# Norms of the last attention's context rows on GpSimd, maxima of cross attention issued between the two halves' scores, and an earlier wait for its first maximum

## The chip, the cores and the metric

One Trainium2 chip, all 8 cores. Each core handles 128 of the 1,024 tokens and repeats the work on keys and values that all tokens share; nothing is exchanged between cores. The metric is the device time of the slowest core in microseconds. Engines are named as in the profile: PE is TensorE, PEld its weight loads, DVE is VectorE, ACT is ScalarE, POOL is GpSimd, SP is SyncE (here a DMA queue).

## The reference

Two blocks, three attentions, one after the other. `x` is 1024 x 128, the context 6404 x 128, 16 heads of 8 dimensions.

```python
# block 1
m = silu(cond) @ ada_w + ada_b                  # shift, scale, gate twice
h = layer_norm(x) * (1 + scale_msa) + shift_msa
q, k, v = split(h @ qkv_w + qkv_b)
x = x + gate_msa * (mha(q, k, v) @ self_o_w + self_o_b)          # "own", 1024 keys
h = layer_norm(x, norm2_g, norm2_b)
k, v = split(context @ kv_w + kv_b)
x = x + mha(h @ q_w + q_b, k, v) @ cross_o_w + cross_o_b         # "cross", 6404 keys
h = layer_norm(x) * (1 + scale_mlp) + shift_mlp
x = x + gate_mlp * (gelu(h @ mlp_w1 + mlp_b1) @ mlp_w2 + mlp_b2)
# block 2
q = ada_ln(x, cond) @ Wq + bq
k, v = split(ada_ln(context, cond) @ Wkv + bkv)
x = x + mha(q, k, v) @ Wp + bp                                   # "last", 6404 keys
# mha: softmax(q k^T / sqrt(8)) v per head; ada_ln: layer norm, then scale and shift
```

All in float32. The keys of "last" come from the layer norm of the context rows (`ada_ln(context)`), which does not depend on the tokens, so it can be done beside the two attentions before it.

## The kernel before, in words

**Numbers.** Queries and keys are cut into three bfloat16 parts each, and a matmul over 51 rows (six blocks of 8 dimensions and three rows for the maximum) gives scores with float32 accuracy. Two heads form a pair: half 0 lies in rows 0 to 50, half 1 in rows 64 to 114 of the array.

**Attention, in three passes per pair.** `attend` runs 8 pairs. A *maximum event* (L1015) multiplies one half's queries with 512 keys (two times 512 for pair 0) and DVE reduces the result to one number per token (`max_part`, L779). When all keys are through, DVE reduces once more to `neg_max`, cuts it into three bfloat16 parts (`cut_maxima`, L798 to L805) and a *turn event* (L995) transposes these into the queries (L772, L773), so that the scores come out with the maximum taken off. A *batch* is four tiles of 128 keys: `scores` (L1031) makes eight score matmuls, keys by tokens, four tiles by two halves, ACT takes exponentials of all in one instruction (L595), and `sum_values` (L1047) multiplies them with the values, four tiles side by side in four column groups. Cross and last attention have 13 batches per pair, 104 in all, and 26 maximum events and a turn per pair.

**Order.** Every engine has its own instruction list, written out by hand. PE in batch g: one event, the scores of batch g + 1, further events but one, the work beside, the last event, the value product of batch g. `events_upto(g)` says how many events may be done by batch g; about two per batch. An event e waits until DVE has freed the bank of event e - 2 (`max_free`); scores of batch g wait for the exponentials of batch g - 2; a value product waits for its exponentials.

**Work beside.** The keys and values of "last" are made 512 context rows at a time (13 chunks). The first two (`HEAD`) are prepared beside own attention and projected between own and cross attention; the other 11 lie beside cross attention, one per 8 batches (`STEP`): chunk k has its row statistics on DVE in batches 8k to 8k + 3 (L686), the variances in batch 8k + 4 (L696, L699), whose inverse root GpSimd takes (`root`, L466), the norms on DVE tile by tile in batches 8k + 6 to 8k + 9 (`normalise_chunk`, L708), the transpose on PE in batch 8k + 11 (`turn_rows`, L933), keys in 8k + 13 (L951) and values in 8k + 17 (L961). ACT evacuates each; GpSimd cuts the keys into parts (L490 to L494).

**Start of cross attention.** The keys of "cross" go to DRAM in parts and come back to the SBUF ring by SP's queue: first the columns below 5120 (`CUT`) of pairs 0 to 3 (`cut_loaded`), later the rest (`pair_loaded`), when the last keys are stored. On GpSimd, behind the last store, stand two roots for the chunks of `HEAD`, memsets of pads and of ones (L453, L328 to L333), and the root of the token norm (L466, one column), which the cross queries wait for. Pairs 0 and 1 of cross and last use queries padded with zeros over all 128 rows (`padded_queries`), so that their maxima use the whole height of the array.

## Time and profile before

| | us |
|---|---|
| median of 3 runs (lowest, highest) | 512.39 (511.3, 515.17) |
| the profiled execution, its time | 514.07 |
| its span on the slowest core (core 6) | 512.2 |
| spans of all cores | 502.3 to 512.2 |
| busy: PE, DVE, ACT, POOL | 422.5, 385.6, 303.8, 98.7 |
| own attention's first maximum to its last value product (core 6) | 48.8 to 105.7 |
| cross attention, first maximum to last value product | 119.9 to 320.1 |
| last attention, the same | 339.1 to 506.0 |

The profile is of one execution, on its slowest core. Busy time of PE includes that of matmuls in flight; idle time named for an engine is what it waited for. Times in the rows are microseconds from the start of the span.

### The profile page before, as it was taken

Reading aid. Unit: us, or ns where it says so; the run is one execution under the profiler, and the core shown is the slowest. Engines: PE = TensorE matmul, PEld = TensorE weight load, DVE = VectorE, ACT = ScalarE, POOL = GpSimd, SP = SyncE. Lnnn points to the kernel's source line nnn. Section 1 sums busy time; section 2 is a strip of 40 time slices with the busy share of each in tenths; the row PEclk is TensorE's granted clock in tenths of the full one; section 3 lists DMA queues with packets and bytes.
Section 4 is the critical chain, followed back from the end, with each engine's and each line's share of the span. In section 5 each row is a group of like instructions: output and inputs, shape, how many; then the busy total and the mean of one; then the engine's idle time right before and its main releaser. Section 6 shows DMA issues by size and latency. Waiting matters only on the chain.

```text
span 512.2 us, 11224 instructions; the slowest of 8 cores (502.3 to 512.2 us)
## 1 busy us (share of the span) xinstructions
PE 422.5 (82%) x4541; PEld 201.9 (39%) x4550; DVE 385.6 (75%) x905; ACT 303.8 (59%) x385; POOL 98.7 (19%) x144
## 2 busy tenths in 40 slices
PE   6566199846789989999999989454999999999895
PEld 5354044423323444444444433321234444444432
DVE  5758569737899988899899850358799999999800
ACT  1346056633446767777677789231367677677674
POOL 4922045540400233321232221000000000000000
PEclk9868589976889999999999999668799999999988
DMA  8179923993303517727211003993024642600000
GB/s 226 47 197 246 191 66 101 181 198 74 106 1 70 102 33 118 141 60 136 65 52 43 32 32 65 140 149 50 2 37 63 97 65 35 97 2 3 1 1 6
DMA packets 16683, 42.69 MB, mean 83 GB/s; under 512 B 3756, under 2 KB 10032, under 8 KB 14944
## 3 DMA queue, kind: packets, MB, share of 16 engines
q1 hardware_dynamic: 15224, 37.06, 37.8%
q0 software_dynamic: 1408, 4.92, 3.7%
q8 instruction: 36, 0.59, 0.5%
q14 instruction: 15, 0.12, 0.1%
HBM read 31.28 MB, written 10.69 MB: 82 GB/s over the span
## 4 chain that ended last, share of the span: by engine, by line
PE 50%; DVE 31%; DMA 8%; issue 5%; ACT 4%; SPq 2%; POOL 0%; POOLq 0%; ACTq 0%
DVE max_part L779 19%; PE ps L1047 17%; PE ps L1015 14%; PE ps L1031 9%; PE ps L951 4%; DMA keys<-own_k_parts 3%; ACT probs L595 3%; DMA cross_k_parts<-kp 2%; DVE xh L708 2%; DVE kp L745 2%; PE ps L961 2%; SPq L387 2%; PE ps L933 2%; DVE stats L686 1%; DVE max_parts L798 1%
## 5 line engine op out<-in xcount | busy, mean ns | idle before, releaser
L779 DVE TENSOR_REDUCE max_part<-ps 128x1 f32<-128x512 f32 (+2 forms) x422 | 279.0, 696 | 39.3 <-PE ps L1015 34.8
L595 ACT ACTIVATE probs<-ps 128x1024 f32<-128x1024 f32 (+1 forms) x224 | 224.6, 1009 | 117.7 <-PE ps L1031 115.1
L1047 PE MATMUL ps<-probs,last_values 128*17 128x256 f32 x816 | 67.0, 395 | 2.0 <-ACT probs L595 1.5
L1047 PE MATMUL ps<-probs,cross_values 128*17 128x256 f32 x816 | 65.7, 387 | 1.6 <-ACT probs L595 1.5
L1015 PE MATMUL ps<-keys,cross_queries 51*128 51x512 bf16 (+1 forms) x156 | 56.8, 378 | 4.0 <-DVE max_part L779 3.2
L1015 PE MATMUL ps<-keys,last_queries 51*128 51x512 bf16 (+1 forms) x156 | 56.8, 378 | 1.4 <-DVE max_part L779 1.3
L1031 PE MATMUL ps<-last_queries,keys 51*128 51x128 bf16 x816 | 56.5, 223 | 1.5 <-issue 0.7
L1031 PE MATMUL ps<-cross_queries,keys 51*128 51x128 bf16 x816 | 55.9, 220 | 1.0 <-DVE max_part L779 0.5
L1015 PE MATMUL ps<-keys,padded_queries 128*128 128x512 bf16 (+1 forms) x95 | 36.4, 438 | 15.4 <-DVE max_part L779 8.3
L1031 PEld LDWEIGHTS ps<-last_queries,keys 51*128 51x128 bf16 x816 | 37.0, 96 | 12.5 <-issue 9.4
L1031 PEld LDWEIGHTS ps<-cross_queries,keys 51*128 51x128 bf16 x816 | 36.7, 95 | 11.4 <-issue 8.9
L466 POOL TENSOR_TENSOR rstd<-mv,minus_half 128x4 f32<-128x4 f32 (+2 forms) x19 | 17.3, 914 | 123.4 <-DVE mv L699 123.4
L490 POOL TENSOR_TENSOR kr<-kf,kp 128x512 f32<-128x512 f32 (+1 forms) x19 | 21.0, 1106 | 86.1 <-ACT kp L547 86.1
L813 DVE TENSOR_REDUCE num<-ps 128x16 f32<-128x64 f32 x24 | 4.2, 214 | 43.9 <-PE ps L1058 43.8
L539 ACT ACTIVATE kf<-ps,cols 128x512 f32<-128x512 f32 (+1 forms) x28 | 18.9, 674 | 27.8 <-PE ps L951 18.0
L1015 PEld LDWEIGHTS ps<-keys,cross_queries 51*128 51x128 bf16 x156 | 14.4, 92 | 50.1 <-DVE max_part L779 30.6
L1015 PEld LDWEIGHTS ps<-keys,last_queries 51*128 51x128 bf16 x156 | 14.4, 93 | 39.9 <-DVE max_part L779 33.0
L1015 PEld LDWEIGHTS ps<-keys,padded_queries 128*128 128x128 bf16 x104 | 9.2, 102 | 41.1 <-DVE max_part L779 31.6
L708 DVE TENSOR_SCALAR xh<-nat,mv,rstd 128x128 f32<-128x128 f32 (+1 forms) x59 | 24.5, 438 | 0.1
L1047 PEld LDWEIGHTS ps<-probs,last_values 128*17 128x17 f32 x816 | 13.9, 96 | 23.6 <-issue 17.1
L1015 PE MATMUL ps<-keys,own_queries 51*128 51x512 bf16 x32 | 12.7, 462 | 12.5 <-issue 5.0
L1047 PEld LDWEIGHTS ps<-probs,cross_values 128*17 128x17 f32 x816 | 14.0, 95 | 22.8 <-issue 13.6
(130 smaller groups left out, 453.6 us busy)
## 6 DMA issues: line engine op xcount, KB each, us to landing
keys<-last_k_parts SPq DMA_DIRECT2D x48, 200.1 KB, 8.4
keys<-cross_k_parts SPq DMA_DIRECT2D x24, 200.1 KB, 7.2
cross_k_parts<-kp POOLq DMA_DIRECT2D x12, 384.0 KB, 12.4
last_k_parts<-kp SPq DMA_DIRECT2D x12, 384.0 KB, 3.8
keys<-cross_k_parts SPq DMA_DIRECT2D x24, 160.0 KB, 11.4
nat<-in_ctx SPq DMA_DIRECT2D x12, 256.0 KB, 2.9
keys<-own_k_parts SPq DMA_DIRECT2D x48, 32.0 KB, 3.8
last_values<-in_ctx_t SPq DMA_DIRECT2D x1, 1024.0 KB, 7.1
```

Of the source, the lines that this page charges most:

```text
L387: sp.dma_start(ring[n % SLOTS][first:first + 2 * DH, into], rows[s * DH:(s + 2) * DH, h, cols]).then_inc(sem(loaded), 16)
L466: nc.gpsimd.tensor_tensor(rstd[:, slot, 0:tiles], mv[:, slot, 0:tiles, 1], minus_half[:, 0:tiles], ALU.pow).then_inc(sem("roots"), 1)
L490: nc.gpsimd.tensor_tensor(kr[:, i, r], kf[:, i, r], parts(0), ALU.subtract).then_inc(sem("pool_split"), 1)
L539: nc.scalar.activation(kf[:, c.index % 2, 0:c.rows], ps[:, banks(c)[1], 0:c.rows], ACT.Identity, bias=KEYS[c.at.name][1])
L595: nc.scalar.activation(probs[:, g % 2, :, 0:n, :].rearrange("p s t q -> p s (t q)"), src, ACT.Exp, scale=SCALE).then_inc(sem(f"{at.name}_e ...
L708: return nc.vector.tensor_scalar(target, source, mv[0:r, slot, t, 0:1], rstd[0:r, slot, t:t + 1], ALU.subtract, ALU.mult)
L745: link(nc.vector.tensor_copy(parts(1), r))
L779: nc.vector.tensor_reduce(max_part[:, p % 2, half, k:k + 1], src.rearrange("p b n -> p (b n)"), AX_X, ALU.max).then_inc(sem(f"{at.name}_ma ...
L951: nc.tensor.matmul(ps[:, banks(c)[1], 0:c.rows], KEYS[c.at.name][0], source(c)[:, 0:c.rows], start=True, stop=True).then_inc(sem("keyed"), 1)
L1015: last = nc.tensor.matmul(ps[:, bank + k, 0:width], q, ring[n % SLOTS][rows, at.ring_at + c0:at.ring_at + c0 + width], start=True, stop=True)
L1031: last = nc.tensor.matmul(ps[:, S_BANK + 2 * (g % 2) + half, n * P:(n + 1) * P], keys[rows_of(half), at.ring_at + t * P:at.ring_at + (t + ...
L1047: last = nc.tensor.matmul(ps[32 * n:32 * n + VW, O_BANK, 0:2 * P], values[at.name][:, t, p, :], probs[:, g % 2, :, n, :], start=(t < TILES ...
```

## The change

Six edits.

1. The norms of "last" rows leave DVE (`normalise_chunk` for these chunks) and go to GpSimd (`normalise`), behind each root: a subtraction of the mean and a multiplication by the inverse deviation, each over up to four tiles (512 wide), with mean and deviation broadcast along the row. The load of the next rows keeps its place in SP's list (batch 8k + 10).
2. The two casts of `cut_maxima` become reductions over an axis of one element; they write the same numbers.
3. In cross attention the wait for all of a pair's keys (`pair_loaded`) moves, for pairs 0 to 3, from the first maximum event to the one that begins with column 5120.
4. `scores` issues four matmuls of half 0 and then four of half 1, where it took the halves in turn; this holds in all three attentions.
5. In cross attention a batch whose next event is a maximum issues it, the scores of the *other* half, then, if it may, the next maximum (of that other half), then the scores of the first half.
6. Work beside and further events follow, as before.

```diff
--- before.py
+++ after.py
@@ -62,7 +62,7 @@
 PIECES = 8
 PADDED = 2
 
-STEP, NORM_AT, TURN_AT, KEYS_AT, VALUES_AT = 8, 6, 11, 13, 17
+STEP, TURN_AT, KEYS_AT, VALUES_AT = 8, 11, 13, 17
 TOKEN_SLOT = 2
 CTX_LOADS = [0, 2, 5, 9, 13]
 
@@ -183,7 +183,6 @@
         g = STEP * k
         for t in range(len(c.tiles)):
             BESIDE["cross"][g + t].append(("row_statistics", c, t))
-            BESIDE["cross"][g + NORM_AT + t].append(("norm", c, t))
         BESIDE["cross"][g + TILES].append(("statistics", c, 0))
         BESIDE["cross"][g + TURN_AT].append(("turn", c, 0))
         BESIDE["cross"][g + KEYS_AT].append(("keys", c, 0))
@@ -422,7 +421,7 @@
             for c in chunks["last"][HEAD:2 * HEAD]:
                 load_nat(c)
 
-            todo = [(STEP * k + NORM_AT + TILES, load_nat, (c,)) for k, c in enumerate(chunks["last"][2 * HEAD:])]
+            todo = [(STEP * k + TILES + 6, load_nat, (c,)) for k, c in enumerate(chunks["last"][2 * HEAD:])]
             todo += [(0, store_keys, (c,)) for c in chunks["last"][:HEAD]]
             todo += [(STEP * k + KEYS_AT + TILES + 1, store_keys, (c,)) for k, c in enumerate(chunks["last"][HEAD:])]
             todo += [(CROSS.per_pair * (p + 1), load_pair, (CROSS, p + SLOTS)) for p in range(PAIRS - SLOTS)]
@@ -466,6 +465,25 @@
                 nc.gpsimd.tensor_tensor(rstd[:, slot, 0:tiles], mv[:, slot, 0:tiles, 1], minus_half[:, 0:tiles], ALU.pow
                                         ).then_inc(sem("roots"), 1)
 
+            normed = 0
+
+            def normalise(c):
+
+                nonlocal normed
+                i, k = c.index % 2, normed_before(c)
+                pool.wait_ge(sem("roots"), rooted)
+                pool.wait_ge(sem("rows_turned"), k - 1)
+                parts = [(P, 0, c.full)] + ([(c.rows % P, c.full, c.full + 1)] if c.rows % P else [])
+                for r, t0, t1 in parts:
+                    each = lambda v: v.unsqueeze(2).broadcast_to([r, t1 - t0, P])
+                    target = xh[0:r, i, t0:t1, :]
+                    nc.gpsimd.tensor_tensor(target, nat[0:r, i, t0:t1, :], each(mv[0:r, i, t0:t1, 0]), ALU.subtract
+                                            ).then_inc(sem("centred"), 1)
+                    normed += 1
+                    pool.wait_ge(sem("centred"), normed)
+                    last = nc.gpsimd.tensor_tensor(target, target, each(rstd[0:r, i, t0:t1]), ALU.mult)
+                last.then_inc(sem("normalised"), 1)
+
             for c in chunks["own"]:
                 root(c.index % 2, len(c.tiles))
             root(TOKEN_SLOT, 1)
@@ -503,6 +521,7 @@
                                kp[:, c.index % STORES, :, 0:c.rows]).then_inc(stored(c)[0], 16)
             for c in chunks["last"][:HEAD]:
                 root(c.index % 2, len(c.tiles))
+                normalise(c)
 
             pool.wait_ge(sem("own_scored"), OWN.batches)
             for r in ring:
@@ -513,6 +532,7 @@
 
             todo = [(0, split, (c,)) for c in chunks["last"][:HEAD]]
             todo += [(STEP * k + TILES, root, (c.index % 2, len(c.tiles))) for k, c in enumerate(chunks["last"][HEAD:])]
+            todo += [(STEP * k + TILES, normalise, (c,)) for k, c in enumerate(chunks["last"][HEAD:])]
             todo += [(STEP * k + KEYS_AT + 1, split, (c,)) for k, c in enumerate(chunks["last"][HEAD:])]
             for _, work, what in sorted(todo, key=lambda t: t[0]):
                 work(*what)
@@ -795,12 +815,12 @@
 
                 dve.wait_ge(sem(f"{at.name}_max_cut"), 4 * p + j + 1)
                 if j == 0:
-                    nc.vector.tensor_copy(parts(0), neg_max[:, :]).then_inc(sem(f"{at.name}_max_cut"), 1)
+                    nc.vector.tensor_reduce(parts(0), neg_max[:, :].unsqueeze(2), AX_X, ALU.max).then_inc(sem(f"{at.name}_max_cut"), 1)
                 elif j == 1:
                     nc.vector.tensor_tensor(max_rest[:, :], neg_max[:, :], parts(0), ALU.subtract
                                             ).then_inc(sem(f"{at.name}_max_cut"), 1)
                 elif j == 2:
-                    nc.vector.tensor_copy(parts(1), max_rest[:, :]).then_inc(sem(f"{at.name}_max_cut"), 1)
+                    nc.vector.tensor_reduce(parts(1), max_rest[:, :].unsqueeze(2), AX_X, ALU.max).then_inc(sem(f"{at.name}_max_cut"), 1)
                 else:
                     nc.vector.tensor_tensor(parts(2), max_rest[:, :], parts(1), ALU.subtract
                                             ).then_inc(sem(f"{at.name}_max_split"), 1)
@@ -833,8 +853,6 @@
                             chunk_row_statistics(c, t)
                         elif what == "statistics":
                             chunk_statistics(c)
-                        elif what == "norm":
-                            normalise_chunk(c, t)
                         elif what == "finish":
                             finish(at, c)
                 finish(at, PAIRS // 2 - 1)
@@ -907,9 +925,6 @@
             token_queries(CROSS)
             split_queries(CROSS)
             make_base(OUT["cross"][1], None)
-            for c in chunks["last"][:HEAD]:
-                for t in range(len(c.tiles)):
-                    normalise_chunk(c, t)
             attend(CROSS, None)
             token_statistics(1e-6)
             token_normalise().then_inc(sem("mlp_normed"), 1)
@@ -997,11 +1012,14 @@
                     last.then_inc(sem(f"{at.name}_max_scored"), 1)
                     return
                 n = PAIRS * at.index + p
+                late = at is CROSS and p < SLOTS
+                if half == 0 and (CUT // CHUNK in chunks if late else 0 in chunks):
+
+                    pe.wait_ge(sem(f"pair_loaded{n % SLOTS}"), 16 * 6 * (n // SLOTS + 1))
                 if chunks[0] == 0 and half == 0:
-                    pe.wait_ge(sem(f"pair_loaded{n % SLOTS}"), 16 * 6 * (n // SLOTS + 1))
                     if at is OWN and p == 0:
                         pe.wait_ge(sem("ones_loaded"), 16 * 2 * SLOTS)
-                    if at is CROSS and p < SLOTS:
+                    if late:
                         pe.wait_ge(sem(f"cut_loaded{p}"), 16 * 6)
 
                     pe.wait_ge(sem(f"{at.name}_q_placed"), 1 + PLACED.index(next(g for g in PLACED if p in g)))
@@ -1017,22 +1035,27 @@
                                             start=True, stop=True)
                 last.then_inc(sem(f"{at.name}_max_scored"), 1)
 
-            def scores(at, g):
+            def begin_scores(at, g):
+                if g % at.per_pair == 0:
+
+                    pe.wait_ge(sem(f"{at.name}_max_free"), at.turn_at[g // at.per_pair] + 1)
+                if g >= 2:
+
+                    pe.wait_ge(sem(f"{at.name}_exps"), g - 1)
+
+            def half_scores(at, g, half):
                 p = g // at.per_pair
-                if g % at.per_pair == 0:
-
-                    pe.wait_ge(sem(f"{at.name}_max_free"), at.turn_at[p] + 1)
-                if g >= 2:
-
-                    pe.wait_ge(sem(f"{at.name}_exps"), g - 1)
                 keys = ring[(PAIRS * at.index + p) % SLOTS]
                 for n, t in enumerate(at.batch_tiles(g)):
-                    for half in range(2):
-                        last = nc.tensor.matmul(ps[:, S_BANK + 2 * (g % 2) + half, n * P:(n + 1) * P],
-                                                keys[rows_of(half), at.ring_at + t * P:at.ring_at + (t + 1) * P],
-                                                queries[at.name][rows_of(half), p, :],
-                                                start=True, stop=True)
-                last.then_inc(sem(f"{at.name}_scored"), 1)
+                    last = nc.tensor.matmul(ps[:, S_BANK + 2 * (g % 2) + half, n * P:(n + 1) * P],
+                                            keys[rows_of(half), at.ring_at + t * P:at.ring_at + (t + 1) * P],
+                                            queries[at.name][rows_of(half), p, :], start=True, stop=True)
+                return last
+
+            def scores(at, g):
+                begin_scores(at, g)
+                half_scores(at, g, 0)
+                half_scores(at, g, 1).then_inc(sem(f"{at.name}_scored"), 1)
 
             def sum_values(at, g):
                 p = g // at.per_pair
@@ -1088,10 +1111,19 @@
                 finished = 0
                 for g in range(at.batches):
 
-                    events(min(done + 1, at.events_upto(g)))
-                    if g + 1 < at.batches:
-                        scores(at, g + 1)
-                    events(max(done, at.events_upto(g) - 1))
+                    if at is CROSS and g + 1 < at.batches and done < at.events_upto(g) and at.events[done][0] == "chunk" and (
+                            (g + 1) % at.per_pair or at.turn_at[(g + 1) // at.per_pair] < done):
+                        begin_scores(at, g + 1)
+                        first = at.events[done][3]
+                        events(done + 1)
+                        half_scores(at, g + 1, 1 - first)
+                        if done < at.events_upto(g) and at.events[done][0] == "chunk" and at.events[done][3] != first:
+                            events(done + 1)
+                        half_scores(at, g + 1, first).then_inc(sem(f"{at.name}_scored"), 1)
+                    else:
+                        events(min(done + 1, at.events_upto(g)))
+                        if g + 1 < at.batches:
+                            scores(at, g + 1)
                     for what, c, _ in BESIDE[at.name][g]:
                         if finished and what == ("keys" if at is OWN else "turn"):
 
```

## Rows read from the trace of the kernel before

**Rows 1.** The page: the chain that ended last, share of the span by engine

```profile
PE 50%; DVE 31%; DMA 8%; issue 5%; ACT 4%; SPq 2%; POOL 0%; POOLq 0%; ACTq 0%
```

**Rows 2.** Stretches: busy us of each engine, clock, DMA; cross attention

```profile
core 6: us, PE busy (x) PEld busy (x) DVE busy (x) ACT busy (x) POOL busy (x), PEclk, DMA share, GB/s
138.00:322.00 184.00, 171.47 (x1992) 79.08 (x1994) 150.71 (x386) 133.35 (x159) 42.56 (x45) 0.98 0.35 70
```

**Rows 3.** Timeline, last attention: start, us, engine, line, out<-in, shape, count [idle before]

```profile
424.31 2.48 DVE L779 TENSOR_REDUCE max_part<-ps 128x1 f32<-128x512 f32 x4 [0.16 <-PE ps L1015]
...
424.52 0.63 PE L1047 MATMUL ps<-probs,last_values 128*17 128x256 f32 x8
...
425.65 0.39 PE L1015 MATMUL ps<-keys,last_queries 51*128 51x512 bf16 x1
425.97 0.63 PE L1047 MATMUL ps<-probs,last_values 128*17 128x256 f32 x8
...
427.17 0.63 PE L1047 MATMUL ps<-probs,last_values 128*17 128x256 f32 x8
```

**Rows 4.** Timeline of PE, cross attention, a batch with keys beside it

```profile
193.82 0.63 PE L1047 MATMUL ps<-probs,cross_values 128*17 128x256 f32 x8
...
194.91 1.12 PE L951 MATMUL ps<-h_t,w 128*128 128x512 f32 x2
195.97 0.39 PE L1015 MATMUL ps<-keys,cross_queries 51*128 51x512 bf16 x1
196.29 0.62 PE L1047 MATMUL ps<-probs,cross_values 128*17 128x256 f32 x8
```

**Rows 5.** Timelines of POOL, ACT, PE and DVE at the start of cross attention

```profile
104.37 2.03 POOL L466 TENSOR_TENSOR rstd<-mv,minus_half 128x4 f32<-128x4 f32 x2
...
106.99 0.80 POOL L333 MEMSET last_values<- 128x400 f32 x1
110.72 0.55 POOL L466 TENSOR_TENSOR rstd<-mv,minus_half 128x1 f32<-128x1 f32 x1 [2.93 <-DVE mv L699]
...
116.12 0.28 ACT L584 ACTIVATE cross_queries<-ps 128x128 bf16<-128x128 f32 x1
...
119.92 1.48 PE L1015 MATMUL ps<-keys,padded_queries 128*128 128x512 bf16 x3 [4.46 <-DMA keys<-cross_k_parts]
...
123.25 3.48 DVE L779 TENSOR_REDUCE max_part<-ps 128x1 f32<-128x1024 f32 x3 [0.31 <-PE ps L1015]
```

**Rows 6.** DMA issues, 84 to 101 us: count, KB each, median us to landing

```profile
keys<-cross_k_parts SPq DMA_DIRECT2D x24, 160.0 KB, 11.4
```

**Rows 7.** Timelines of POOL and DVE: a GpSimd subtraction, two small VectorE operations

```profile
96.56 1.15 POOL L490 TENSOR_TENSOR kr<-kf,kp 128x512 f32<-128x512 f32 x1 [4.17 <-ACT kp L547]
...
97.06 0.68 DVE L798 CAST max_parts<-neg_max 128x2 bf16<-128x2 f32 x1
...
184.07 0.88 DVE L805 TENSOR_TENSOR max_parts<-max_rest,max_parts 128x2 bf16<-128x2 f32 x1
```

**Rows 8.** Groups by line, DVE, 138 to 322: count, busy us, mean ns, idle before

```profile
L708 DVE TENSOR_SCALAR xh<-nat,mv,rstd 128x128 f32<-128x128 f32 x42 | 19.0, 453 | 0.0
```

**Rows 9.** Timeline of PE, cross attention: value products, three plain batches, then values

```profile
167.26 0.63 PE L1047 MATMUL ps<-probs,cross_values 128*17 128x256 f32 x8
...
171.35 0.63 PE L1047 MATMUL ps<-probs,cross_values 128*17 128x256 f32 x8
...
173.99 0.63 PE L1047 MATMUL ps<-probs,cross_values 128*17 128x256 f32 x8
```

**Rows 10.** Timeline of PE, one plain batch of cross attention

```profile
207.73 0.39 PE L1015 MATMUL ps<-keys,cross_queries 51*128 51x512 bf16 x1
207.74 0.49 PE L1031 MATMUL ps<-cross_queries,keys 51*128 51x128 bf16 x6
208.03 0.39 PE L1015 MATMUL ps<-keys,cross_queries 51*128 51x512 bf16 x1
208.07 0.27 PE L1031 MATMUL ps<-cross_queries,keys 51*128 51x128 bf16 x2
```

**Rows 11.** Groups by line, ACT, 138 to 322 us

```profile
L595 ACT ACTIVATE probs<-ps 128x1024 f32<-128x1024 f32 x96 | 97.7, 1025 | 43.6 <-PE ps L1031 42.0
```

More of the change, by code:

```diff
@@ L1018, in event @@
                 last.then_inc(sem(f"{at.name}_max_scored"), 1)
-            def scores(at, g):
-                p = g // at.per_pair
+            def begin_scores(at, g):
                 if g % at.per_pair == 0:
-                    pe.wait_ge(sem(f"{at.name}_max_free"), at.turn_at[p] + 1)
+                    pe.wait_ge(sem(f"{at.name}_max_free"), at.turn_at[g // at.per_pair] + 1)
                 if g >= 2:
                     pe.wait_ge(sem(f"{at.name}_exps"), g - 1)
+            def half_scores(at, g, half):
+                p = g // at.per_pair
                 keys = ring[(PAIRS * at.index + p) % SLOTS]
                 for n, t in enumerate(at.batch_tiles(g)):
-                    for half in range(2):
-                        last = nc.tensor.matmul(ps[:, S_BANK + 2 * (g % 2) + half, n * P:(n + 1) * P],
-                                                keys[rows_of(half), at.ring_at + t * P:at.ring_at + (t + 1) * P],
-                                                queries[at.name][rows_of(half), p, :],
-                                                start=True, stop=True)
-                last.then_inc(sem(f"{at.name}_scored"), 1)
+                    last = nc.tensor.matmul(ps[:, S_BANK + 2 * (g % 2) + half, n * P:(n + 1) * P],
[6 more added lines that the diff above has]
+                half_scores(at, g, 1).then_inc(sem(f"{at.name}_scored"), 1)
             def sum_values(at, g):
```

## The prediction

> **What bounds the kernel now.** I read the chain that ended last, then the busy time by stretch, then single batches of TensorE. The chain [rows 1] is half TensorE and a third VectorE: no single engine, but a hand-over between the two. The busy time of the stretch of cross attention, 138 to 322 us [rows 2], says the same: TensorE 171.5 of 184 us, VectorE 150.7. This stage carries the keys and values of the last attention beside its own work, and nearly all of the change lies in it.
>
> How two engines can both look full is seen in two batches of the last attention, which has nothing beside it [rows 3]. From one value product (L1047) to the next there are 1.45 us, then 1.20, so 2.65 for two batches, in which VectorE reduces four maxima in 2.48 us, 0.62 each. Each maximum (L1015) may start only when VectorE has finished the one two before it. In the short batch both maxima are issued at once; in the one behind it the second comes only 1.13 us after the value product began (425.65 less 424.52). TensorE is marked busy, but VectorE sets the pace.
>
> A batch with work of the next chunk beside it is long [rows 4]: keys, 2.47 us from 193.82 to 196.29. Behind the value product come a maximum and the scores, from 194.91 the projection, and at 195.97 the second maximum, which alone costs 0.32 before the next value product. That is what the interleaving wants to hide.
>
> The third place is the start of cross attention [rows 5]: the queries are placed at 116.40 (116.12 plus 0.28), but the first maximum starts at 119.92 after an idle 4.46 ended by a DMA.
>
> **The change, part by part.** The sum is made against the profiled execution: span 512.2, time 514.07 (1.9 around it). The runs shown have their median at 512.39, 1.7 lower; the result will be a median, so the sum comes off 512.39.
>
> *Start, the wait.* The first ten maxima of pair 0 need only columns below 5120. Their loads, 24 of 160 KB, were issued before 101 us and took 11.4 us in the median [rows 6], so they are there by 112; the wait that ends at 119.92 is for the rest. Taken away, the start is ready at 116.5: 3.4 us. The event that first needs the rest has ten events of 1.16 us (3.48 for three [rows 5]) ahead of it, so it isn't met again.
>
> *Start, the norms of the first two chunks.* VectorE loses eight norms, which lay in time it had free (0). GpSimd gains, behind each root, two 512-wide two-operand instructions. The nearest row is its 512-wide subtraction, 1.15 us [rows 7]; with hand-over 2.4 per chunk. The two roots start at 104.37 and the queue then holds the pad memsets and the root of the token norm, at 110.72 [rows 5]. The queue was done by 107.8 (106.99 plus 0.80); with 4.85 more it is at 112.65, 1.95 behind the time at which the token root is asked for. The token chain, and so the start, slips from 116.5 to about 118.45. Net 1.4 us. Bounds for the GpSimd instruction, since none here has a broadcast operand: 1.01, which the root takes for four elements (2.03 for two [rows 5]; net 2.0), and twice 1.15 (start at 123.3, so a loss of 3.4). I take 1.15: same width, two inputs.
>
> *Norms in cross attention.* VectorE loses 42 instructions of 453 ns, 19.0 us [rows 8]. Not all is on the path. Three plain batches behind a keys batch, two of them with a norm, take 4.09 us (167.26 to 171.35), and the values batch behind them, with another, 2.64 (to 173.99) [rows 9]. Without norms three plain batches go at 2.65/2, so 3.97, and the first begins with an idle VectorE, say 3.85; the values batch is worked out next at 2.47. Together 0.3 to 0.45 per chunk, by 11 chunks 3.3 to 5; I take 4.5. Bounds: 0 and all 19.0. GpSimd spends 2.4 us more per chunk, of which a chunk has some 14; the turn that needs the result comes seven batches (some 10 us) after the statistics, so it is covered; were GpSimd to need more than that for root and norm, the turn would wait for it and TensorE's whole queue behind it.
>
> *Interleaving.* In a batch with keys beside it the order becomes maximum, half the scores, second maximum, other half, projection. If the second maximum goes at once, its 0.32 is hidden: 33 such batches, 10.5 us. But it must wait for VectorE. The batch in front of keys and turn is a short one, and behind a short one the second maximum may go at 1.13 [rows 3]; plus 0.25 for it and the scores (512 columns at the granted clock of 0.98 [rows 2], so the 2.4 GHz level, are 0.21), plus the projection 1.06 [rows 4] gives 2.44 against 2.47 now. The wait takes the place of the exposed maximum: 0. In plain batches the halves already overlap: at 207.73 to 208.34 [rows 10] a maximum starts, scores start 0.01 later, and a later maximum starts at 208.03 before two earlier score matmuls at 208.07. Two maxima and eight scores, 2,048 columns, take 0.61; two streams side by side need 0.43 plus the 0.1 before the value product. At most 0.08 is left, and only where VectorE isn't awaited: 0. What is queued behind the new wait: the second half's scores, so ScalarE's exponentials, up to 0.35 later, where there is about as much slack (rival 3). Range -3 to +10.5.
>
> The Trainium skill (TensorE: Matmul & The Clock Gate, Part 3) says matmuls start and end in program order. By it, the row above could not be, and the new order in own and last attention (four of one half, then four of the other) would lose where the old one paired them. By the trace it loses about nothing, since the free half runs ahead. The sum is 0 by the row; by the page it would be rival 4.
>
> *Casts made reductions.* A cast of two elements that meets a GpSimd instruction waits for its end: 0.68 at 97.06, while L490 runs 96.56 to 97.71 [rows 7]. A two-input subtraction waits as well: 0.88 at 184.07 [rows 7]. The four small operations are a chain, so the wait moves to the subtraction behind the cast: 0.3 us in all. In last attention GpSimd is idle: 0.
>
> *Load order.* The chunk loads keep their place on SyncE's queue (batch 8k + 10) and their signal comes earlier: 0.
>
> Sum: 1.4 + 4.5 + 0 + 0.3 = 6.2 us. 512.39 less 6.2 is 506.2; rounded **506**. (The profiled execution would go from 514.07 to 507.9.)
>
> **Rivals.**
> 1. *The second maximum isn't held.* Without norms VectorE might be ahead at each long batch. For: it loses 19 us of work. Against: the 1.13 stands in last attention, where VectorE has no norms at all. Gain 6.2 + 10.5, less a little: **496**. Chance 0.18.
> 2. *Hidden anyway.* The norms filled gaps in which VectorE waited, and GpSimd's extra work takes the whole start gain (its instructions at 1.5 us or more). For: in last attention a plain batch has 1.32, cross with a norm 1.36 (4.09/3), hardly more. Gain 0 to 2: **511.5**. Chance 0.22.
> 3. *Slower: the wait ahead of the scores.* Each batch is now a loop: the second maximum waits for VectorE, the second half's scores for it, the exponential (1.03 [rows 11]) for them, the value product for that. If scores end 0.15 after one value product starts, then 0.07 + 1.03 + 0.07 gives 1.32 to the next, exactly the present mean. Point of decision: a round trip over 1.32. With 0.2 over in some 78 batches, 15.6 us, less 6.2: **522**; with 0.12, 515.5. For: in keys batches ScalarE has the projection's two evacuations to do as well. Against: it is busy 133 of 184 us [rows 2]. Chance 0.11, middle at 518.
> 4. *TensorE keeps strict order.* Then last attention's short batches need three stretches of 512 columns and 0.1, 0.74, where they now take 0.61: 0.13 in up to 46 batches, 6 us, **512**. Against: [rows 10] is a start out of order. Chance 0.04.
>
> The likeliest case has 0.45, its own range 502.5 to 509.5.
>
> **How the numbers follow.** About what a measurement can tell is 1%: 507.3 and 517.5. Faster: the likeliest case lies two thirds below 507.3 (0.30), all of rival 1 (0.18) and a sliver of rival 2 (0.02): 0.50. Slower by over 1%: half of rival 3 (0.05), and the start's bound with nothing gained (0.02), 0.07, say 0.08. Same: 0.42. Range 494 to 514: it takes in rival 1 with more of the 19 us, rival 2 and 4 whole, and leaves out most of rival 3 and what lies below.
>
> **What would show it.** Start: the first padded maximum starts about 2 us after the queries are placed less than before, no DMA ahead of it, GpSimd's token root later by 2. Norm: GpSimd pairs of 1.15 us. Cross: plain batches 1.1 to 1.5, values batch 2.4 to 2.5, keys still 2.4 to 2.5 with the second maximum before the projection and a wait on the reduction ahead of it. Last attention: still 2.65 for two. Wrong if keys batches fall to 2.2 (rival 1), if value products wait for the exponential (rival 3), or if GpSimd's instructions are far from 1.15.

## The result, and the profile after

The changed kernel takes **520.98 us** (median; 518.4 to 523.3), the kernel before 511.85 beside it: ratio 1.018, 95% interval 1.014 to 1.023. It is slower by 9 us, where 506 and a range up to 514 were forecast. Each time below is the median of all runs of a kernel, while a ratio is taken from those of them in the chip's usual, faster state, so the two can differ a little.

The page of after, in its parts 4 (chain that ended last), 2 (granted clock in 40 slices of 13 us, in tenths) and 1 (busy us, share of the span, instructions):

```profile
PE 60%; DVE 21%; issue 6%; ACT 4%; DMA 4%; POOL 3%; SPq 2%; POOLq 0%; ACTq 0%
...
PEclk9987559976855799999999999758699999999999
...
PE 435.9 (84%) x4550; PEld 207.3 (40%) x4550; DVE 361.8 (70%) x854; ACT 304.5 (59%) x385; POOL 125.8 (24%) x172
```

The chain has moved from VectorE to TensorE (50 and 31% in [rows 1], now 60 and 21%). VectorE lost 24 us of work, as the norms say, and the time still rose. The clock row tells where to look: in the twelfth to fourteenth slice, 143 to 182 us, it reads 5, 5 and 7, where the page of before reads 8, 9 and 9.

To find the place I took eight boundaries from the timeline of each of the eight cores and the median over the cores. All tables by stage below are made so; a stage ends where the next begins.

| us | own attention | start of cross | ramp to first value product | pair 0 | pairs 1 to 6 | rest up to last | last |
|---|---|---|---|---|---|---|---|
| before | 56.2 | 14.4 | 21.1 | 26.3 | 138.8 | 32.7 | 166.3 |
| after | 61.0 | 12.5 | 22.0 | 37.5 | 132.9 | 33.0 | 166.5 |
| difference | +4.8 | -1.9 | +0.9 | **+11.2** | **-5.9** | +0.3 | +0.2 |

The start and the long stage did what was forecast in sum. Two stages in which the sum had nothing, own attention and pair 0, lost 16 us.

Stretches of core 5 of after: TensorE, its loads, VectorE, ScalarE and GpSimd busy, the clock, DMA:

```profile
core 5: us, PE busy (x) PEld busy (x) DVE busy (x) ACT busy (x) POOL busy (x), PEclk, DMA share, GB/s
127.00:140.00 13.00, 9.92 (x50) 4.86 (x48) 11.88 (x17) 5.77 (x9) 5.04 (x6) 1.00 0.17 59
140.00:171.00 31.00, 30.78 (x169) 10.02 (x170) 18.94 (x37) 9.22 (x9) 3.90 (x4) 0.51 0.07 22
175.00:200.00 25.00, 22.99 (x283) 10.77 (x279) 21.85 (x55) 19.49 (x23) 11.66 (x12) 1.00 0.52 88
```

and of core 6 of before:

```profile
123.00:137.00 14.00, 11.03 (x60) 5.73 (x60) 13.56 (x16) 6.09 (x10) 4.49 (x5) 0.98 0.37 96
137.00:144.00 7.00, 5.93 (x40) 2.02 (x41) 4.70 (x11) 3.01 (x4) 1.39 (x2) 0.51 0.16 56
144.00:167.00 23.00, 20.68 (x225) 8.00 (x226) 22.27 (x59) 13.12 (x15) 1.94 (x2) 1.00 0.23 42
```

In both the clock falls to 0.51, so to the 1.2 GHz level, when the maxima of the ramp, which wait for VectorE, are over. Before, it is back after 7 us. After, it stays down for the whole of pair 0, 31 us in this row, 34 as the median of the cores (5 before; both counted from the end of the ramp to the end of pair 6), though TensorE is busy 30.78 of 31 us. The other engines have time: VectorE is busy 18.9 of 31.

What TensorE does there is the new order, in a timeline (start, us, engine, line, operands, shape, count) of core 5 of after:

```profile
143.74 1.06 PE L1070 MATMUL ps<-probs,cross_values 128*17 128x256 f32 x8
144.73 0.61 PE L1033 MATMUL ps<-keys,padded_queries 128*128 128x512 bf16 x1
145.28 0.60 PE L1050 MATMUL ps<-cross_queries,keys 51*128 51x128 bf16 x4
145.81 0.61 PE L1033 MATMUL ps<-keys,padded_queries 128*128 128x512 bf16 x1
146.35 0.61 PE L1050 MATMUL ps<-cross_queries,keys 51*128 51x128 bf16 x4
146.89 0.61 PE L1033 MATMUL ps<-keys,padded_queries 128*128 128x512 bf16 x1
147.43 1.06 PE L1070 MATMUL ps<-probs,cross_values 128*17 128x256 f32 x8
```

Pair 0's batches carry pair 1's maxima, and those are padded: they take all 128 rows. Between two of them the scores of one half (51 rows) stand alone. Nothing overlaps: five pieces of 0.54 and a value product of 1.0 make 3.69 per batch. Seven batches go so; at the 2.1 that such a batch takes in the kernel before once the clock is up, they would be 11 us shorter, the whole loss of this stage.

My account of edit 6 ("further events follow, as before") is wrong, and the diff shows it: the line `events(max(done, at.events_upto(g) - 1))` is gone from the TensorE loop. Outside the interleaved batches the second maximum now stands behind the work beside. In own attention, timeline of core 1 of after, then of core 1 of before:

```profile
85.31 0.63 PE L1070 MATMUL ps<-probs,own_values 128*17 128x256 f32 x8
85.87 0.39 PE L1033 MATMUL ps<-keys,own_queries 51*128 51x512 bf16 x1
...
86.42 1.16 PE L976 MATMUL ps<-w,last_values 128*128 128x128 f32 x8
87.51 0.39 PE L1033 MATMUL ps<-keys,own_queries 51*128 51x512 bf16 x1
...
87.84 0.64 PE L1070 MATMUL ps<-probs,own_values 128*17 128x256 f32 x8
88.68 0.39 PE L1033 MATMUL ps<-keys,own_queries 51*128 51x512 bf16 x1 [0.20 <-DVE max_part L799]
...
90.28 0.63 PE L1070 MATMUL ps<-probs,own_values 128*17 128x256 f32 x8
```

```profile
84.50 0.62 PE L1047 MATMUL ps<-probs,own_values 128*17 128x256 f32 x8
85.05 0.39 PE L1015 MATMUL ps<-keys,own_queries 51*128 51x512 bf16 x1
...
85.51 0.39 PE L1015 MATMUL ps<-keys,own_queries 51*128 51x512 bf16 x1
85.83 1.16 PE L961 MATMUL ps<-w,last_values 128*128 128x128 f32 x8
...
86.93 0.64 PE L1047 MATMUL ps<-probs,own_values 128*17 128x256 f32 x8
...
88.95 0.63 PE L1047 MATMUL ps<-probs,own_values 128*17 128x256 f32 x8
```

Before, both maxima go ahead of the projection (85.83) and VectorE reduces beside it; after, the second starts at 87.51, VectorE gets its work late, and the next batch waits for it (88.68): it takes 2.44 (87.84 to 90.28), before 2.02 (86.93 to 88.95).

### The profile page after: what moved, and what is told of

It reads as the page before. It is cut to its first block, busy times and chain, and to the rows that moved or that the text cites. A ratio compares the mean times of both kernels' runs of the same rounds, so it can differ in the third digit from the quotient of the medians.

```text
span 519.9 us, 11286 instructions; the slowest of 8 cores (512.3 to 519.9 us)
## 1 busy us (share of the span) xinstructions
PE 435.9 (84%) x4550; PEld 207.3 (40%) x4550; DVE 361.8 (70%) x854; ACT 304.5 (59%) x385; POOL 125.8 (24%) x172
## 3 DMA queue, kind: packets, MB, share of 16 engines
q1 hardware_dynamic: 15224, 37.06, 38.2%
## 4 chain that ended last, share of the span: by engine, by line
PE 60%; DVE 21%; issue 6%; ACT 4%; DMA 4%; POOL 3%; SPq 2%; POOLq 0%; ACTq 0%
PE ps L1070 20%; PE ps L1033 17%; DVE max_part L799 15%; PE ps L1050 11%; PE ps L966 4%; PE ps L976 3%; ACT probs L615 3%; DMA keys<-own_k_parts 3%; POOL keys L497 3%; PE ps L948 1%; PE ps L1081 1%; DMA nat<-in_x_all 1%; SPq L386 1%; DVE max_parts L825 1%; PE ps L997 1%
## 5 line engine op out<-in xcount | busy, mean ns | idle before, releaser
L1070 PE MATMUL ps<-probs,cross_values 128*17 128x256 f32 x816 | 69.6, 408 | 1.6 <-ACT probs L615 1.5
L1050 PE MATMUL ps<-cross_queries,keys 51*128 51x128 bf16 x816 | 69.6, 228 | 0.2 <-DVE cross_queries L793 0.2
L1070 PE MATMUL ps<-probs,last_values 128*17 128x256 f32 x816 | 65.9, 389 | 2.2 <-ACT probs L615 1.6
L1033 PE MATMUL ps<-keys,cross_queries 51*128 51x512 bf16 (+1 forms) x156 | 54.1, 379 | 6.5 <-DVE max_part L799 2.9
L1050 PE MATMUL ps<-last_queries,keys 51*128 51x128 bf16 x816 | 53.8, 220 | 0.5 <-DVE last_queries L793 0.5
L1033 PE MATMUL ps<-keys,padded_queries 128*128 128x512 bf16 (+1 forms) x104 | 44.6, 482 | 10.0 <-DVE max_part L799 7.0
L1050 PEld LDWEIGHTS ps<-cross_queries,keys 51*128 51x128 bf16 x816 | 42.4, 98 | 15.3 <-issue 13.8
L1033 PEld LDWEIGHTS ps<-keys,last_queries 51*128 51x128 bf16 x156 | 14.4, 93 | 39.6 <-DVE max_part L799 32.8
L559 ACT ACTIVATE kf<-ps,cols 128x512 f32<-128x512 f32 (+1 forms) x28 | 18.9, 677 | 16.6 <-PE ps L966 15.1
L512 POOL TENSOR_TENSOR kp<-kr,kp 128x512 bf16<-128x512 f32 (+1 forms) x19 | 21.0, 1107 | 1.5
```

The lines of the kernel that those rows point to most:

```text
L512: nc.gpsimd.tensor_tensor(parts(2), kr[:, i, r], parts(1), ALU.subtract).then_inc(split_done(c)[0], 1)
L559: nc.scalar.activation(kf[:, c.index % 2, 0:c.rows], ps[:, banks(c)[1], 0:c.rows], ACT.Identity, bias=KEYS[c.at.name][1])
L1033: last = nc.tensor.matmul(ps[:, bank + k, 0:width], q, ring[n % SLOTS][rows, at.ring_at + c0:at.ring_at + c0 + width], start=True, stop=True)
L1050: last = nc.tensor.matmul(ps[:, S_BANK + 2 * (g % 2) + half, n * P:(n + 1) * P], keys[rows_of(half), at.ring_at + t * P:at.ring_at + (t + ...
L1070: last = nc.tensor.matmul(ps[32 * n:32 * n + VW, O_BANK, 0:2 * P], values[at.name][:, t, p, :], probs[:, g % 2, :, n, :], start=(t < TILES ...
```

## The experiments

### One edit taken back at a time

Theory: the two lost stages have separate causes, the pieces alone in pair 0 and the middle event in own attention. Rival: the changed order of scores costs in all stages.

**x1**, pair 0 without interleaving:

```diff
-  ... and at.events[done][0] == "chunk" and (
+  ... and at.events[done][0] == "chunk" and at.events[done][1] >= PADDED and (
```

> The changed kernel, but in cross attention's batches whose next maximum is a padded one (128 rows high; these are the batches of pair 0) the interleaving is off: maximum, all eight scores, then the further maxima. Theory A (TensorE's low clock in pair 0 comes from the halves of the scores standing alone between full-height maxima): pair 0 falls from 37.5 us to about 26.5, the low stretch that begins at 137 us from 31-34 us to 3-10, and the time from 521 to about 510. Rival B (the low clock comes with the earlier start or with GpSimd's new work, whatever the order of the scores): pair 0 stays near 37, time 519 to 522.

Measured: 508.55, ratio to before 0.994 (0.992 to 0.997), 12.4 below after. Pair 0 is 25.5 (24.7 to 26.1 over the cores), the time at the low clock, counted as above, 5.1 us, all other stages within 0.7 of after.

**x2**, the middle event back in the batches that aren't interleaved:

```diff
                             scores(at, g + 1)
+                        events(max(done, at.events_upto(g) - 1))
```

> The changed kernel with the line put back that issues all events but the last ahead of the work beside (it was deleted from TensorE's loop for every batch that isn't interleaved, so for all of own attention). Theory A (own attention lost its 3 to 5 us because the middle maximum now stands behind the projection): first own maximum to last own value product goes back from 59-66 us to 53-59, time 521 to about 517. Rival B (own attention lost it by the order four plus four of the scores, or by the reductions that replace the casts): own stays at 59-66, time 520 to 522.

Measured: 517.63, ratio 1.010 (1.007 to 1.014). Own attention 55.9, pair 0 38.0: one stage mended, the other not; last attention is 1.5 longer than in after, which stays unexplained. Own attention differs by 6 to 9 us from core to core within most runs, but its medians bear the line out: 60.8 to 61.5 in the four kernels without it (after, x1, x3, y6), 55.6 to 58.4 in the eleven with it.

**x3**, the halves of the scores in turn again in batches that aren't interleaved:

```diff
-  half_scores(at, g, 0)
-  half_scores(at, g, 1)...
+  for n, t in enumerate(at.batch_tiles(g)):
+      for half in range(2):
+          ...
```

> The changed kernel with scores() in the old order (the halves in turn) in own and last attention and in cross batches that aren't interleaved; the interleaved batches stay. Theory A: nothing moves by over 1 us (last attention already takes the same 17.6 to 18.5 per pair in both kernels), time 520 to 522. Rival B (four plus four costs time in own attention, where many batches have no maximum behind them): own 3 us shorter, time 517 to 518.

Measured: 516.25, ratio 1.009 (1.006 to 1.012), 4.7 below after. That is not one stage: start and ramp together 1.3 less, last 0.7 less. And on two of the eight cores, 0 and 7, pair 0 took 25.3, as in x1, on the others 37.4. Stretches of core 0, then core 1, of x3, in the columns of above:

```profile
137.00:160.00 23.00, 22.75 (x234) 9.43 (x233) 21.83 (x51) 12.88 (x14) 3.11 (x3) 1.00 0.17 40
```

```profile
137.00:160.00 23.00, 23.00 (x123) 7.00 (x115) 14.23 (x28) 6.69 (x7) 3.10 (x3) 0.50 0.05 15
```

One program, one execution, one stretch: 234 matmuls at the 2.4 GHz level or 123 at 1.2. The batch of above on core 0 of x3:

```profile
137.25 0.63 PE L1076 MATMUL ps<-probs,cross_values 128*17 128x256 f32 x8
137.81 0.39 PE L1033 MATMUL ps<-keys,padded_queries 128*128 128x512 bf16 x1
138.13 0.39 PE L1050 MATMUL ps<-cross_queries,keys 51*128 51x128 bf16 x4
...
139.43 0.63 PE L1076 MATMUL ps<-probs,cross_values 128*17 128x256 f32 x8
```

2.18 us against 3.69. Interleaving with the clock up costs pair 0 little (25.3; core 7 of x1, not interleaved and with the clock up as well, has 24.7); the 12 us are the clock. In x2, core 7 also had 25.3. Nothing in the profile says why these cores escaped the fall at the end of the ramp; no core that had fallen got the clock back before these batches were over.

A piece alone costs 0.54 at 1.2 GHz and 0.32 at 2.4 GHz. Full-height maxima right behind one another are 0.42 to 0.43 apart at 1.2 GHz (three take 1.48 us in [rows 5], four take 1.86 us at 121.36 in the timeline of the start below, both at the low clock; the last of each row is marked with 0.61), so 512 columns are some 0.21 at twice the clock. The Trainium skill (TensorEngine Tiling, Key Properties) says that a change of the tiling mode drains the engine; the trace agrees in that each change between full-height maxima and half-height scores costs about 0.11 us more than the columns, at either level.

**x4**, x1 to x3 together:

> All three edits above at once. If the losses are those two (11 us in pair 0, 4 in own attention) and the gains stay (about 6 us in pairs 1 to 6 of cross, about 1.8 at its start), the time is 512 less 6 to 8: 504 to 507, faster than both kernels. If the gains in pairs 1 to 6 hang on the same order of the scores that costs the clock, 508 to 512.

Measured: 503.21, ratio 0.984 (0.978 to 0.990). Own 56.9, start 12.8, pair 0 25.7, pairs 1 to 6 133.5. With both repaired the losses are gone, and this kernel beats both.

### What the rest of the change is worth

**y1**, x4 with all norms back on VectorE (the `norm` entries of cross attention, and the eight of the first two chunks; no `normalise` on GpSimd):

> The three edits of the last run kept, but all norms back on VectorE, tile by tile, where the kernel before had them (42 in cross attention, 8 ahead of it). It separates the two sources of the 5.3 us gained in pairs 1 to 6 of cross attention (138.8 to 133.5). As predicted (all from the norms, the interleaving gives 0): pairs 1 to 6 back at 138 to 139, time about 503 plus 5, less up to 2 at the start (GpSimd's token root isn't delayed): 506 to 509. Rival (the interleaving gives it, the norms were hidden): pairs 1 to 6 at 133 to 134, time 501 to 503.

**y3**, the changed kernel with the TensorE loop and the score order of before, so norms, reductions and early wait alone:

> The norms on GpSimd, the reductions and the earlier wait kept; TensorE's loop and the order of the scores as in the kernel before. As predicted (norms give all): pairs 1 to 6 at 133 to 134, time 503 to 505. Rival (interleaving gives it): 138 to 139, time 508 to 510. The two may also need each other: then both this run and the one with the norms on VectorE lie between.

Measured: y1 507.87 (0.987, 0.980 to 0.994); y3 512.60 over all runs, 508.3 and 508.8 in the two that its ratio rests on (0.989, 0.981 to 0.997); before took 513.03 beside both. The stage of pairs 1 to 6 tells more than the totals. In y1 it is 136.2. In y3 the median of the cores is 139.1, but there the clock fell once more, in pairs 1 and 2: for 13.6 us on four cores, for 3.4 on two. Only cores 2 and 4 kept it. The same stretch on core 1, then on core 2 of y3:

```profile
175.00:188.00 13.00, 12.73 (x89) 6.10 (x87) 7.22 (x17) 5.70 (x8) 0.40 (x1) 0.50 0.79 126
```

```profile
175.00:188.00 13.00, 13.00 (x153) 6.35 (x152) 10.48 (x25) 10.52 (x12) 6.01 (x6) 1.00 0.57 101
```

The stage is 141.1 on core 1 and 135.6 on cores 2 and 4, and the latter is what the norms are worth with the clock up. By kind of batch, from one value product to the next, pairs 2 to 6 (means of a core that kept its clock there; batch number mod 8):

| us | 0 | 1 values | 2 | 3 turn | 4 | 5 keys | 6 | 7 | sum |
|---|---|---|---|---|---|---|---|---|---|
| before | 1.35 | 2.63 | 1.53 | 2.18 | 1.27 | 2.47 | 1.44 | 1.46 | 14.32 |
| after, x1, x4 | 1.27 | 2.42 | 1.39 | 1.90 | 1.22 | 2.50 | 1.43 | 1.56 | 13.68 |
| y1, interleaving alone | 1.37 | 2.66 | 1.40 | 1.97 | 1.22 | 2.50 | 1.40 | 1.50 | 14.01 |
| y3, norms alone | 1.24 | 2.46 | 1.50 | 2.11 | 1.27 | 2.47 | 1.43 | 1.51 | 13.99 |

Of the 138.8 of before, interleaving alone takes 2.6, norms alone 3.2, both 5.9 (132.9 in after; 132.8 on the cores of x4 that kept the clock). So the two simply add up, as they do in the table: 0.31 and 0.33 per eight batches, 0.64 together. (Both y1 and y3 also hold the reductions and the early wait.) The norms lay in batches 6, 7, 0 and 1, and most of their gain is in the last two of these; the interleaving's is in the turn batch and the one ahead of it. The keys batch gains nothing from either.

Two turn batches show how the interleaving gains, one of after (core 5), then one of before (core 6). In after the second maximum and the remaining scores start together at 189.98, and the transpose follows at 190.31. In before the second maximum stands alone behind the transpose, and the value product waits for it, 0.31 us.

```profile
189.98 0.39 PE L1033 MATMUL ps<-keys,cross_queries 51*128 51x512 bf16 x1
189.98 0.40 PE L1050 MATMUL ps<-cross_queries,keys 51*128 51x128 bf16 x4
190.31 0.66 PE L948 MATMUL ps<-ident,xh 128*128 128x128 f32 x4
```

```profile
176.44 0.66 PE L933 MATMUL ps<-ident,xh 128*128 128x128 f32 x4
177.03 0.39 PE L1015 MATMUL ps<-keys,cross_queries 51*128 51x512 bf16 x1
177.34 0.63 PE L1047 MATMUL ps<-probs,cross_values 128*17 128x256 f32 x8
```

### Is the clock's fall the interleaving's?

**y5**, the kernel before, with interleaving only where the maxima are padded, so beside pair 0:

```diff
+  if at is CROSS and ... and at.events[done][1] < PADDED and (...):
+      ...                                 # as in the change
```

> The kernel before, with the interleaving in cross attention only where the next maximum is a padded one; norms, casts, waits and the other batches as before. Theory A (that order alone keeps TensorE's clock low): pair 0 rises from 26.3 to 37 to 38 us on most cores, on others (where the clock never falls at the end of the first maxima) it stays at 25 to 26, nothing between; time 520 to 523. Rival (it takes the shorter norms or the earlier start as well): pair 0 at 26, time 511 to 513.

Measured: 527.93, ratio 1.026 (1.020 to 1.033). Pair 0 is 38.2, as in after, with 34 us at the low clock there. This one edit makes that loss without any of the others. The rest of the total comes in part from a second fall of the clock in pairs 1 and 2, as in y3, here on five of the cores: the slowest core, 0, has 144.1 for pairs 1 to 6, cores 3 and 4, which kept the clock, 138.8.

**y6**, the changed kernel with pair 1's queries not padded: `PADDED = 1`.

> The changed kernel with PADDED 1 for 2: the maxima of pair 1, issued in pair 0's batches, use 51 rows as in the pairs behind, so no full-height matmul but the values and transposes stands between the halves of the scores (last attention gets this too). Theory A1 (the low clock comes from serial pieces: a full-height maximum can't run beside half a set of scores, so a batch needs 3.7 us where five pieces of 0.54 and the values follow one another): pieces overlap, pair 0's batch at the low level about 2.6 to 2.9 us, pair 0 at most 33 to 35 even if the clock stays low. Theory A2 (the clock looks at how much of the array works): it stays low in pair 0 in spite of the overlap, and perhaps in last attention's first pair too, where last rises above 166.5. Rival: clock back at once, pair 0 at 25 to 26, time 508 to 511.

Measured: 522.22, ratio 1.015 (1.008 to 1.021). Pair 0 31.6, better than 37.5 and far from 25.5; the last attention's 172.5 is new. Stretches of core 0 of y6:

```profile
141.00:168.00 27.00, 24.05 (x196) 10.28 (x196) 19.79 (x43) 10.41 (x11) 3.50 (x4) 0.50 0.08 25
...
356.00:386.00 30.00, 26.32 (x191) 9.08 (x192) 19.83 (x39) 10.13 (x10) 0.00 (x0) 0.50 0.00 1
```

and of core 6 of before, in last attention:

```profile
366.00:396.00 30.00, 28.54 (x361) 11.91 (x362) 28.20 (x54) 19.64 (x21) 0.00 (x0) 1.00 0.28 43
```

With nothing full-height between them the two halves overlap again, a batch is 2.92, and the clock still doesn't come back while these batches last. It now stays low in the last attention too, for 30.7 us on every core. In before it falls at about the same place, some 16 us behind the first maximum, but is back after 10 us, at 366; in after it is down for 10 us as well. The last attention is not interleaved, and y6 differs from after there in the padding alone: with the padded maxima of pair 1 the clock comes back sooner, which is worth some 6 us (172.5 against 166.5). Beside pair 0 they are not enough: with the pieces one after the other (after) the clock stays low in spite of them, with the scores in one piece (x1) it returns.

### The start, and the order of scores

**z1**, before with four scores of one half, then four of the other; **z2**, before with the early wait alone; **z3**, x4 with the norms of the first two chunks back on VectorE:

```diff
# z1
-  for n, t in enumerate(at.batch_tiles(g)):
-      for half in range(2):
+  for half in range(2):
+      for n, t in enumerate(at.batch_tiles(g)):
# z2
+  late = at is CROSS and p < SLOTS
+  if half == 0 and (CUT // CHUNK in chunks if late else 0 in chunks):
       pe.wait_ge(sem(f"pair_loaded{n % SLOTS}"), ...)
# z3
   root(c.index % 2, len(c.tiles))
-  normalise(c)
```

> The kernel before with the order of the scores alone changed: four of half 0, then four of half 1, in all three attentions. As predicted (0; the free half runs ahead): own 56, pair 0 26.3, pairs 1 to 6 138.8, last 166.3 to 166.5, time as before within 1 us. What the run with the paired scores hints at: up to 1.5 us in the first maxima and scores of cross attention and 0.7 in last. Rival 4 (strict order of starts): last attention 6 us longer, 172, and time 6 to 12 us up.

> The kernel before with the earlier wait alone. Last own value product to first cross maximum: 14.4 us before, 11.7 with the earlier wait and the norms on VectorE. Expected 11.7 again, so time 2 to 3 us less than before: 508.5 to 510. Rival (what comes earlier here waits later, for the rest of the keys or the transposes): start 11.7 but the first maxima 2 us longer, time as before.

> A candidate that should beat both kernels: the three edits kept, and the norms of the first two chunks back on VectorE, which has time for them there, so that GpSimd's root for the token norm isn't delayed; the other eleven chunks' norms stay on GpSimd. Start 11.7 against 12.8, all else as in the run with all three edits: time 1 us below it, 502 (ratio to before 0.981). Rival (the start is set elsewhere by then): as that run, ratio 0.984.

Measured, against before: z1 1.005 (1.000 to 1.011), z2 0.991 (0.985 to 0.997), z3 0.987 (0.980 to 0.993). The start is 14.1 in z1, 11.4 in z2, 11.4 in z3, and 12.8 in x4. So the early wait gives 3.0, and the norms of the first chunks on GpSimd take 1.4 back. z1's last attention is 166.8 against 166.3: strict order, which asked for 6 us there, isn't met. Nor does another stage of z1 stand out: own attention is 1.1 longer, within its spread, the others within 0.5, so the half per cent of its ratio has no place. The 1 us that z3 was to gain over x4 can't be seen in its ratio, only in its start.

**w1** is x4 with the four-plus-four order kept (x1 and x2 only), **w2** is x4 again:

> The changed kernel with two of the three edits (no interleaving at padded maxima, the middle event put back) and the scores left in the order four plus four. If that order costs what the run with paired scores seemed to give (4.7 us), the time is 507 to 508 where all three edits gave 503; if it costs nothing, as the stages of the kernel before with that order alone say, it is within 1 us of the next run, and the 4.7 were a difference in how many cores had the low clock.

> All three edits again, the same kernel as before, on the same chip as the run just named, as its partner: 503 to 505, ratio to the kernel before 0.984.

Measured: w1 504.50, ratio 0.985 (0.981 to 0.988); w2 503.13, 0.982 (0.979 to 0.984). The 4.7 of x3 was not the order's own effect, and 1.4 with overlapping intervals isn't settled. w2 confirms x4: three repairs turn +9 into -8 to -10 us. z3 can't be told from them.

## Why the prediction was wrong, point by point

*Interleaving: 0, range -3 to +10.5 of gain.* This is the step that failed. I worked it out for batches in which both maxima and scores are half-height [rows 10] and put that over all batches. Pair 0's batches, whose maxima are padded [rows 5], weren't costed. There the halves overlap nothing and the clock, fallen at the end of the ramp, doesn't return: 11.2 us lost. The fall was to be seen in the trace of before, 137 to 144 us at 0.51, and I looked only at the mean of the stage, 0.98 [rows 2]. With the 2.6 gained in pairs 1 to 6 the term comes to some -8.6, outside its own range. In the half-height batches the argument for keys held: 2.44 forecast, 2.50 measured, 2.47 before. For the turn batch it gave 0, and 0.21 came (y1).

*A deleted line, not read.* The middle event had no term. In own attention it costs 4.8 us, and x2 gives 5.1 back. The prediction had nothing on own attention but the order of scores.

*Start.* 3.4 for the wait was 3.0 (z2). The delay by GpSimd was 1.95 and came as 1.1 to 1.4 (z3, y1 against x4); net 1.4, measured 1.9. No DMA stands ahead of the first maximum any more, and the GpSimd instructions take 1.04, against the 1.15 taken. Timeline of core 5 of after:

```profile
106.79 1.05 POOL L465 TENSOR_TENSOR rstd<-mv,minus_half 128x4 f32<-128x4 f32 x1
107.92 1.04 POOL L480 TENSOR_TENSOR xh<-nat,mv 128x512 f32<-128x512 f32 x1
109.04 1.04 POOL L484 TENSOR_TENSOR xh<-xh,rstd 128x512 f32<-128x512 f32 x1
...
120.83 0.28 ACT L604 ACTIVATE cross_queries<-ps 128x128 bf16<-128x128 f32 x1
121.36 1.86 PE L1033 MATMUL ps<-keys,padded_queries 128*128 128x512 bf16 x4 [1.20 <-ACT cross_queries L604]
```

*Norms: 4.5.* Alone they gave 3.2 in pairs 1 to 6 (y3, with the clock up), 0.33 per chunk where 0.3 to 0.45 was forecast: right in kind, a little too large. The values batch came (2.46 for 2.47); the three plain ones lost 0.07 (4.25 to 4.18) where 0.24 was forecast (4.09 to 3.85), and the rest came in the turn batch and the one ahead of it, which had no term. The whole stage gained 5.9, near the forecast 4.5, but that was luck: 2.6 of it is the interleaving, which was put at 0 there.

*Casts made reductions: 0.3, because the wait moves.* It moved. Timeline of VectorE, core 5 of after:

```profile
99.85 0.16 DVE L823 TENSOR_REDUCE max_parts<-max_rest 128x2 bf16<-128x2 f32 x1
100.05 1.01 DVE L825 TENSOR_TENSOR max_parts<-max_rest,max_parts 128x2 bf16<-128x2 f32 x1
```

The second reduction takes 0.16, and the last subtraction 1.01. Its 0.3 us by itself was not measured.

*Load order, order of scores, last attention: 0.* Nothing contradicts the first; last attention moved 0.2; the second is open: z1 was 1.005 (1.000 to 1.011) of before, and w1 1.4 us above w2.

*Rivals.* Rival 1 (second maximum not held) needed keys batches of 2.2: they are 2.50. Rival 2 (hidden anyway) would have had the norms at next to nothing; they gave 3.2. Rival 3 had the right side and the wrong mechanism. Its mark was value products that wait for exponentials: the idle time of TensorE for ScalarE ahead of all value products of cross attention in after is 1.5 us by the page's groups. Rival 4 falls with z1. A start out of order is still to be seen in after. The new order puts four scores between the two maxima of a batch, yet on core 5 a fifth has started when the second maximum starts at 188.44, and three are left for 188.49:

```profile
188.21 0.39 PE L1033 MATMUL ps<-keys,cross_queries 51*128 51x512 bf16 x1
188.21 0.44 PE L1050 MATMUL ps<-cross_queries,keys 51*128 51x128 bf16 x5
188.44 0.38 PE L1033 MATMUL ps<-keys,cross_queries 51*128 51x512 bf16 x1
188.49 0.33 PE L1050 MATMUL ps<-cross_queries,keys 51*128 51x128 bf16 x3
```

The rule that the Trainium skill gives for this (TensorE: Matmul & The Clock Gate, Part 3: matmuls start in program order) is not what these rows and [rows 10] show.

Open: what decides on which core the clock falls at the end of the ramp; why most cores of y3 and y5 lost it again in pairs 1 and 2; why pieces standing alone go with a clock that stays low; whether the four-plus-four order costs 1 us or more.

## What to carry to other kernels

When the order on one engine is rewritten, go through each kind of batch that the new loop meets, the first and the padded ones too, and through the deleted lines as closely as the added ones. Read the granted clock in short stretches, not as a stage's mean: a short low stretch in the old kernel marks the place where a new order can lengthen it. And split a stage's gain by kinds of batches before giving it to one edit.

## What the runs showed of the hardware

- TensorE's clock can stay at either of two levels under one and the same program: a batch took 2.18 us on one core and 3.69 on others in the same execution (x3), and the lower state held for 31 us with TensorE busy 30.78 of them.
- A group of half-height matmuls alone between full-height ones costs about 0.11 us more than its columns, at 1.2 and at 2.4 GHz (0.54 and 0.32). Two halves side by side hide each other: a maximum and four scores of the other half start together at 189.98, and the next matmul follows 0.33 later.
- A half-height matmul can start ahead of earlier ones of the other half (208.03 ahead of 208.07 in [rows 10]).
- A GpSimd instruction with a broadcast operand, 512 wide, takes 1.04 us. A reduction of two elements on VectorE takes 0.16 and was not seen to wait for GpSimd: in after, none of two elements that began while a GpSimd instruction ran took over 0.17, where a subtraction of the same size took up to 1.02.
